# Small vector-engine work of the next batch, moved to tile 1 of its attention pairs

**Trace summary.** One profiled execution on the slowest core, in us unless ns is written; L12 is line 12 of the kernel. 1 busy time (PEld: TensorE's weight loads), 2 busy tenths in 40 slices (PEclk: granted clock), 3 DMA queues, 4 the chain that ended last, 5 costly groups with the idle time before them and its releaser, 6 DMA issues.

```text
span 1087.4 us, 22864 instructions
## 1 busy us (share of the span) xinstructions
PE 1014.7 (93%) x6183; PEld 802.6 (74%) x6184; DVE 739.5 (68%) x1677; ACT 518.5 (48%) x1133; POOL 477.3 (44%) x418
## 2 busy tenths in 40 slices
PE   5459999999889999999999999999999889999995
PEld 4438888887557777777778777777688558888884
DVE  7446666745577788877887788888556746766642
ACT  2033334422366677767776677777401214443421
POOL 3733444433343744646464644443125514443422
PEclk9989999999899999999999999999999999999998
DMA  9646454422101123222232313232576434545230
GB/s 332 171 156 152 106 112 112 105 49 30 59 1 49 41 78 99 79 69 73 76 99 79 85 54 98 80 98 79 178 235 216 177 112 112 159 109 112 47 57 8
DMA packets 88899, 112.57 MB, mean 104 GB/s; under 512 B 10257, under 2 KB 65809, under 8 KB 88785
## 3 DMA queue, kind: packets, MB, share of 16 engines
q1 hardware_dynamic: 73936, 94.20, 28.6%
q0 software_dynamic: 14304, 16.87, 9.0%
q10 hardware_dynamic: 576, 0.53, 0.2%
HBM read 64.14 MB, written 51.34 MB: 106 GB/s over the span
## 4 chain that ended last, share of the span: by engine, by line
PE 84%; DVE 8%; issue 3%; ACT 1%; DMA 1%; another core or an unknown queue 1%; POOL 1%; POOLq 0%; DVEq 0%; SPq 0%; ACTq 0%
PE bank L1766 11%; PE bank L1793 11%; PE bank L1583 7%; PE bank L1581 7%; PE bank L1585 7%; PE bank L1754 5%; PE bank L1756 5%; PE bank L1755 5%; PE bank L1593 4%; PE bank L1595 3%; PE bank L1594 3%; PE bank L1566 3%; PE bank L1866 3%; PE bank L1741 2%; PE bank L1742 2%
## 5 line engine op out<-in xcount | busy, mean ns | idle before, releaser
L929 ACT ACTIVATE shared<-bank,small 128x512 f32<-128x512 f32 x256 | 176.7, 690 | 90.8 <-DVE small L1394 89.8
L1394 DVE TENSOR_REDUCE small<-bank 128x1 f32<-128x512 f32 x256 | 174.9, 686 | 41.8 <-PE bank L1756 41.7
L846 ACT CAST split_rows_and_inner<-bank 128x512 fp32r<-128x512 f32 x78 | 45.8, 587 | 238.3 <-PE bank L1566 177.7
L1766 PE MATMUL bank<-constants,shared 128*128 128x128 f32 x1024 | 156.3, 275 | 2.3 <-ACT shared L929 0.7
L1766 PEld LDWEIGHTS bank<-constants,shared 128*128 128x128 f32 x1024 | 122.2, 141 | 45.0 <-issue 13.9
L1583 PE MATMUL bank<-expert_weights_low,split_rows_and_inner 128*128 x312 | 144.2, 462 | 0.0
L1585 PE MATMUL bank<-expert_weights_high,split_rows_and_inner 128*128 x312 | 143.1, 459 | 0.0
L1581 PE MATMUL bank<-expert_weights_high,split_rows_and_inner 128*128 x312 | 125.1, 401 | 2.7 <-DVE split_rows_and_inner L1173 2.5
L1754 PE MATMUL bank<-expert_weights_high,shared_split 128*128 128x512 f32 x256 | 122.7, 479 | 2.4 <-POOL shared_split L672 1.4
L663 POOL TENSOR_TENSOR shared<-shared 128x512 f32<-128x512 f32 x32 | 41.3, 1289 | 189.0 <-DVE shared L1404 185.5
L1178 DVE TENSOR_TENSOR split_rows_and_inner<-bank,split_rows_and_inner 128x512 fp32r<-128x512 f32 x78 | 53.9, 692 | 100.9 <-ACT split_rows_and_inner L846 98.9
(11 more groups left out here) (201 smaller groups left out, 2194.5 us busy)
## 6 DMA issues: line engine op xcount, KB each, us to landing
rows_by_expert<-empty_rows SPq DMA_DIRECT2D x34, 516.0 KB, 5.3
expert_weights<-w SPq DMA_DIRECT2D x32, 512.0 KB
shared<-rows_by_expert SPq DMA_DIRECT2D x78, 129.0 KB
expert_weights<-wo SPq DMA_DIRECT2D x16, 512.0 KB
shared<-inverse_sums SPq DMA_DIRECT2D x64, 128.0 KB, 2.9
attended_transposed<-shared SPq DMA_DIRECT2D x32, 256.0 KB, 5.1
expert_weights<-attended_transposed SPq DMA_DIRECT2D x2, 2048.0 KB, 10.8
shared<-attended_transposed SPq DMA_DIRECT2D x2, 2048.0 KB
```

The source lines that it names most:

```text
L929: nc.scalar.activation(prob[k % 4], bank[k % 4][:, :], ACT.Exp, bias=negmax[:, k % 8:k % 8 + 1], accum_out=psum[par][:, hh * GT + qt:hh * ...
L1394: V.tensor_reduce(negmax[:, k % 8:k % 8 + 1], bank[k % 4][:, :], AX.X, ALU.max, negate=True).then_inc(max_ready, 1)
L1766: last = tr(bank[4 + k % 2][:, c * P:(c + 1) * P], prob[k % 4][:, c * P:(c + 1) * P], ident)
```

**Timings so far.**

| what | value |
|---|---|
| median of 3 runs | 1086.75 us (1083.92 to 1087.16) |
| profiled execution, its own time | 1089.22 us |
| its span | 1087.4 us |
| mean granted TensorE clock | 0.985 |
| TensorE matmul busy | 1014.7 us (93%) |
| VectorE busy | 739.5 us (68%) |
| ScalarE busy | 518.5 us (48%) |
| GpSimd busy | 477.3 us (44%) |
| TensorE's share of the chain that ended last | 84% |
| VectorE's share of it | 8% |

**Task.**

```python
def rms_norm(x, w, eps=1e-06):
    xf = x.astype(jnp.float32)
    var = jnp.mean(xf * xf, axis=-1, keepdims=True)
    return (xf * jax.lax.rsqrt(var + eps)).astype(x.dtype) * w
...
q = rms_norm(hidden_states @ wq_a, q_a_norm_w) @ wq_b
...
ckv = hidden_states @ wkv_a
compressed_kv, k_pe = (ckv[..., :KV_RANK], ckv[..., KV_RANK:])
...
kv = rms_norm(compressed_kv, kv_a_norm_w) @ wkv_b
...
attn = jnp.einsum('bhqd,bhkd->bhqk', query_states, key_states) * SOFTMAX_SCALE
attn = jax.nn.softmax(attn.astype(jnp.float32), axis=-1).astype(query_states.dtype)
out = jnp.einsum('bhqk,bhkd->bhqd', attn, value_states)
...
x = x + 0.5 * _L0_ffn_ref(_layernorm(x, axis=-1), ...)
x = x + _L0_attn_ref(_layernorm(x, axis=-1), ...)
x = x + 0.5 * _L0_ffn_ref(_layernorm(x, axis=-1), ...)
```

**Modification.** The pieces are the same; four conditions change the tile at which they are given, and in one case the pair. The variance of the rows of the next batch moves from tile 3 to tile 1 of pair 0; the variance of the latents from tile 3 to tile 1 of pair 3; the statistics of the first two row blocks of the batch after next from tile 3 of pair 7 to tile 1 of pair 6; those of the last two from tile 6 to tile 1 of pair 7. The three conditions on keys stay.

```diff
@@ -1341,9 +1341,9 @@
             def prepare(b, j, k):
 
-                if (j, k) == (0, 3) and b > 1:
+                if (j, k) == (0, 1) and b > 1:
                     row_variance(b)
-                elif (j, k) == (3, 3):
+                elif (j, k) == (3, 1):
                     latent_variance(b)
                 elif (j, k) == (5, 5):
                     lower_keys(b, 0, 6)
@@ -1351,9 +1351,9 @@
                     lower_keys(b, 1, 6)
                 elif (j, k) == (6, 5):
                     lower_keys(b, 2, 6)
-                elif (j, k) == (7, 3) and b + 1 < B:
+                elif (j, k) == (6, 1) and b + 1 < B:
                     row_stats(b + 1, (0, 1))
-                elif (j, k) == (7, 6) and b + 1 < B:
+                elif (j, k) == (7, 1) and b + 1 < B:
                     row_stats(b + 1, (2, 3))
```

**Outcome.** Run time stayed within half a per cent, down by 0.49%.

| | before | after |
|---|---|---|
| median, 6 runs each | 1086.49 us | 1080.24 us |
| lowest and highest | 1083.92 to 1088.66 us | 1077.87 to 1083.30 us |
| profiled execution, its own time | 1089.22 us | 1083.30 us |
| its span | 1087.4 us | 1081.5 us |
| mean granted clock | 0.985 | 0.977 |

The ratio on record is 0.9951, with a 95% interval from 0.9933 to 0.9969: by it the kernel became 5.3 us faster, give or take 2 us. It is not the quotient of the two medians, 0.9943, which lie 6.2 us apart. No change was forecast, and a range from 1083.0 us up; the measured time lies under it.

The account below looks back on a forecast made before the run. The prediction took the tensor engine to bound the attention stage, with hardly a wait to win back and no work added or removed. 1086.75 us less about 0.6 us gave 1086.2 us, range 1083.0 to 1089.0 us.

Parts of the forecast that it names:

- TensorE hardly waits here: Attention stage: the tensor engine is the bound, its longest nameable waits 1.8, 1.4 and 1.0 us, so hardly anything to win.
- A piece freed at tile 3 or 6 gives back a few tenths of a microsecond, 0 to 2 us in all: Tiles 3 and 6: pieces stood ahead of a copy the tensor engine uses one tile later; nine pairs gain 0 to 2 us.
- The length of the pieces: Nine moved vector-engine pieces: 2 x 0.49 + 3 x 0.79 + 4 x 0.75 = 6.4 us.
- At tile 1 each piece fits into the wait for the attended output: Tile 1: the vector engine idles 1.6 us per pair behind it; each piece fits, and nothing behind starts later.
- The way to a slower kernel: Pairs concerned: output wait too short, row maxima, exponentials and transposes late by 6.4 us, 1093.1 us; slower by over 0.3%: 0.06.
- Nobody waits for the earlier results on GpSimd: The vector engine's results reach GpSimd some 3 us earlier, and nobody waits for them there.
- The sum: Whole kernel: 1086.75 less about 0.6 gives 1086.2 us, range 1083.0 to 1089.0; within 0.3%: 0.84.
- 0.6 us for the places: Whole kernel: the gain of about 0.6 us taken off 1086.75 us for moving the pieces to other tiles.

**Why the prediction was wrong.**

**The main cause.** In an attention pair without work for the next batch VectorE's free time lies at tiles 2 and 3, most of it in the wait for the attended output at tile 2. Behind the row maximum given at tile 3 it has one idle time of 0.17 to 0.20 us until that wait in the next pair, and in the seven pairs that held a piece there it had none. Work at tile 3 therefore makes VectorE's copies of turned tiles and its row maxima late, and TensorE waits for them twice: its transposes of tile 6 for VectorE's copy of turned tile 4 out of the same bank, and those of tile 0 of the next pair for ScalarE's copy of tile 6, which stands behind an exponential that had waited for its row maximum. The pair grows by the length of the work less 0.10 us. Seven pieces of 0.49, 0.65 and 0.79 us stood at tile 3, and the pairs that held them took 0.40, 0.55 and 0.70 us longer. Moved to tile 1 they stand ahead of the wait for the attended output, where a piece of 0.6 us costs nothing. With blank work of the same kinds and sizes at the old places the kernel took 1085.03 us, a ratio of 0.9991 to the kernel before: the gain was gone. The pair stage, from the first to the 31st copy of the attended output, became 4.25 us shorter (447.01 to 442.76 us, at a granted clock of 1.00 in both), of the 5.3 us measured (3.4 to 7.2 us).

**"TensorE hardly waits here": this step failed.** It was read from the waits in front of matmuls, of which the window from 545 to 615 us had 0.2 us. Matmul rows are pipelined and their ends modelled, so that they show a short wait only in part: between those 31 copies they were busy 445.5 of 447.0 us before and 442.7 of 442.8 us after, so that 1.5 of the 4.25 us stood there as idle time, most of it in gaps too short for the list of waits. The weight loads of the same engine show far more. In the window of the prediction, before the change:

```profile
PEld bank L1766 <- issue: 2.3, 6, 0.5
PEld bank L1766 <- ACT shared L929: 2.1, 4, 0.6
```

L1766 is the transpose of the exponentials, L929 the exponential, and "issue" a wait with no releaser named. From 310 to 790 us these two rows had 20.8 us together before and 14.2 us after. The names in them mislead: where the transposes of tiles 6 and 0 stood still, their exponentials had ended 1.1 to 1.4 us and 0.7 us earlier, and a copy out of PSUM only 0.1 us earlier. The Trainium skill, page "Perfetto Trace Analysis", section "Identifying the Most-Contended Engine", says that the matmuls' busy share is no good measure of how close a kernel is to its roofline, since pipelined instructions look smaller in the trace, and that the share of the peak rate reached and the busy share of the weight loads are to be used instead. By that rule there was room here, and the trace agrees: matmuls were busy 93% of the span before and weight loads 74%.

**"A piece freed at tile 3 or 6 gives back a few tenths of a microsecond, 0 to 2 us in all": the copy behind the piece was named rightly, the size was not.** It measured 4.25 us. The lookahead of three tiles of scores was taken for slack. But the transposes also need the copy of two tiles earlier, which that lookahead does not cover, and a late engine must have idle time in which to catch up: in a stretch of pair 7, from 423.8 to 434.4 us, VectorE was busy for 10.52 of 10.58 us. Its share of the whole, 68%, or 80% in the stage, says nothing of that. At tile 6 the estimate of hardly anything was right: a reduction in each of 30 pairs added only 0.5 us there.

**The length of the pieces** was summed to 6.4 us. For the variances the prediction took the distance from the start of the piece to the next row, 0.49 and 0.79 us, but for the statistics their busy time, 0.75 us, where the next row starts 0.65 us behind. Measured alike, the nine pieces are 6.0 us. Less the two of 0.65 us at tile 6, and less 0.10 us for each of the seven others, that is the 4.0 us by which the pairs with pieces became shorter.

**"At tile 1 each piece fits into the wait for the attended output": right.** With a reduction of 0.68 us added there in all 30 pairs the kernel took 1079.19 us, a ratio of 0.9951 like that of the changed kernel. The way to a slower kernel, 1093.1 us, in which that wait was too short, is ruled out by the same run, and by what the pieces left of the wait: 0.79 and 0.89 us, and in the tightest case, the statistics now in pair 6, 0.31 us.

**"Nobody waits for the earlier results on GpSimd": right.** The kernel with blank work at the old places had the early results and no gain. They came earlier than the 3 us that were said: the latents' variance of pair 3 stood 3.1 us behind the start of the copy of the output before and 1.7 us ahead of it after, 4.8 us in all.

**The sum** stood on the step that failed: with 0.6 us for the places it came to 1086.2 us. With a cost of its own length, less 0.1 us, for each piece at tile 3, it would have been 4.0 us, 1082.7 us, which is still 2.5 us above the median measured.

**What stays open.** 4.25 us are shown in the lengths of the pairs, and the interval of the ratio, 3.4 to 7.2 us, holds them. The rest, 1 us by the ratio and 2 us by the medians, isn't explained. The two profiled spans differ by 5.9 us, but outside those 30 pairs the traces also differ in the granted clock (0.97 and 0.96 ahead of the first copy, 1.00 and 0.86 between the last two, 0.98 and 0.97 behind), so that their difference isn't a measure of the change. Why a piece at tile 6 can be caught up at almost no cost is seen only in the wait that shrinks by it.

**What to carry to other kernels.**

Before work is placed in a loop in which TensorE looks saturated, read where the helper engine's idle time lies within one turn, not its share of the whole. Here work just ahead of the wait for TensorE was free, at tile 1 and nearly so at tile 6, and work soon behind it, at tile 3, was paid at nearly full length. Look for TensorE's waits in its weight loads, take the named and the unnamed ones together, and check a named releaser against the time at which it ended. Compare the length of turns that hold the work with turns that don't; here the trace of the kernel before had the answer in it, 15.01 us beside 14.34 us. A gain of 0.5% in a kernel whose runs scatter by nearly that much is best read from such lengths, and proved by putting blank work back in the old place.

**What was not expected of the hardware.**

The same 32 matmuls (attended output of the last pair) took 3.67 us in one trace and 5.36 us in the other, with VectorE and ScalarE busy for only 1.5 us each in the stretch around them. The timeline of before, then its window around them (PEclk is the mean granted clock):

```profile
783.49 3.67 PE L1793 MATMUL bank<-shared 128*64 128x256 f32 x32
```

```profile
core 0: us, PE busy (x) PEld busy (x) DVE busy (x) ACT busy (x) POOL busy (x), PEclk, DMA share, GB/s
780.50:787.20 6.70, 5.12 (x42) 3.50 (x41) 1.55 (x4) 1.51 (x4) 1.25 (x1) 1.00 0.33 116
```

The same of the kernel after:

```profile
778.77 5.36 PE L1793 MATMUL bank<-shared 128*64 128x256 f32 x32
```

```profile
775.90:784.10 8.20, 6.66 (x42) 4.40 (x40) 1.48 (x4) 1.51 (x4) 1.27 (x1) 0.79 0.29 88
```

The granted clock was 1.00, all at 2.4 GHz, in the one and 0.79, partly at 1.2 GHz, in the other, and ahead of both matmul groups TensorE had waited about 1 us. In this trace that took back 1.65 us of the gain. Nothing points to the change as its cause: the last pitch, between the copies of the attended output of the last two pairs, was 10.94 us before, 12.59 us in this trace, and 10.85 to 10.94 us in five further traces, four of which hold the whole change.
